# Holding back the loads of x tiles 2 to 15 until the first half of Wv has landed

**Profiler page.** One profiled execution on the slowest core, in us unless ns is written; L12 is line 12 of the kernel. 1 busy time (PEld: TensorE's weight loads), 2 busy tenths in 40 slices (PEclk: granted clock), 3 DMA queues, 4 the chain that ended last, 5 costly groups with the idle time before them and its releaser, 6 DMA issues.

```text
span 848.6 us, 12790 instructions; the slowest of 8 cores (844.7 to 848.6 us)
## 1 busy us (share of the span) xinstructions
PE 805.8 (95%) x3769; PEld 346.3 (41%) x3769; DVE 505.2 (60%) x463; ACT 585.8 (69%) x608; POOL 284.4 (34%) x391
## 2 busy tenths in 40 slices
PE   0899999996999999999999999999999999999996
PEld 0455443442444344334444444444444443444442
DVE  3353679974333356556666675675665576665675
ACT  3254000001998799899888988989898898988744
POOL 3244247466620022622222333223233222342233
PEclk9999999998999999999999999999999999999998
DMA  9684897744300000160301011110102011011122
GB/s 206 143 166 102 123 194 169 135 90 111 125 1 1 1 1 1 51 100 3 74 26 37 26 38 51 38 38 25 39 26 63 25 38 38 25 39 46 42 75 100
DMA packets 61015, 55.81 MB, mean 66 GB/s; under 512 B 48019, under 2 KB 50196, under 8 KB 59924
## 3 DMA queue, kind: packets, MB, share of 16 engines
q1 hardware_dynamic: 54240, 40.41, 18.3%
q0 software_dynamic: 5552, 8.78, 7.1%
q10 hardware_dynamic: 1158, 5.80, 2.3%
HBM read 43.85 MB, written 8.39 MB: 62 GB/s over the span
## 4 chain that ended last, share of the span: by engine, by line
PE 85%; DVE 7%; DMA 4%; issue 1%; ACT 1%; POOL 1%; DVEq 0%; POOLq 0%; ACTq 0%; SPq 0%
PE psA L686 28%; PE psB L705 26%; PE psB L617 8%; PE psB L751 6%; PE psA L617 5%; PE psB L725 5%; PE psB L527 4%; DMA W<-wvt 3%; DMA U<-hr 2%; DVE hr L860 2%; DVE hr L864 2%; DVE rec L861 1%; PE psB L755 1%; PE psA L634 1%; PE psB L529 1%
## 5 line engine op out<-in xcount | busy, mean ns | idle before, releaser
L1089 ACT ACTIVATE xs<-psA 128x1024 bf16<-128x1024 f32 x512 | 515.4, 1024 | 185.6 <-PE psA L686 172.1
L914 DVE RECIPROCAL rec<-psB 64x512 f32<-64x512 f32 x63 | 211.4, 3355 | 184.1 <-PE psB L705 183.2
L686 PE MATMUL psA<-hr,U 128*128 128x512 bf16 x1024 | 306.9, 382 | 9.2 <-POOL hr L379 7.3
L705 PE MATMUL psB<-xs,U 128*128 128x512 bf16 x1024 | 305.6, 380 | 0.0
L705 PEld LDWEIGHTS psB<-xs,U 128*128 128x128 bf16 x1024 | 100.1, 98 | 122.5 <-issue 3.3
L686 PEld LDWEIGHTS psA<-hr,U 128*128 128x128 bf16 x1024 | 89.8, 97 | 146.7 <-issue 63.1
L330 POOL TENSOR_SCALAR vv<-mv 128x1 f32<-128x1 f32 x60 | 13.5, 225 | 326.5 <-DVE mv L845 325.9
L617 PE MATMUL psB<-W,U 128*128 128x512 bf16 x432 | 98.2, 384 | 0.4 <-DVE rec L861 0.4
L617 PE MATMUL psA<-W,U 128*128 128x512 bf16 x336 | 75.1, 379 | 1.7 <-DVE rec L861 1.5
L379 POOL COPY hr<-U 64x512 bf16<-64x512 bf16 x64 | 38.8, 607 | 78.3 <-PE psA L686 69.9
L725 PE MATMUL psB<-W 128*128 128x512 bf16 x192 | 64.9, 379 | 0.0
(11 more groups left out here) (151 smaller groups left out, 618.6 us busy)
## 6 DMA issues: line engine op xcount, KB each, us to landing
xs<-x SPq DMA_DIRECT2D x32, 512.0 KB, 4.5
out<-x1g SPq DMA_DIRECT2D x15, 512.0 KB, 2.7
xs<-wrm ACTq DMA_DIRECT2D x3, 1024.0 KB, 5.8
W<-wvt POOLq DMA_DIRECT2D x2, 1024.0 KB, 25.0
W<-wkpt POOLq DMA_DIRECT2D x1, 2048.0 KB, 26.5
W<-wqpt POOLq DMA_DIRECT2D x1, 2048.0 KB, 20.6
xs<-wim ACTq DMA_DIRECT2D x2, 1024.0 KB, 7.8
hr<-wim SPq DMA_DIRECT2D x2, 1024.0 KB, 4.9
```

What stands on the lines that cost most here:

```text
L686: ins = e.matmul(ps[:, 512 * k:512 * k + 512], U1[:, T * (h // 2) + 128 * kt:T * (h // 2) + 128 * kt + 128], qz[:, QG * (hc % NB):QG * (hc ...
L705: ins = e.matmul(pv, U2[:, o:o + 128], PT[:, 1024 * (i % NB) + 512 * k:1024 * (i % NB) + 512 * k + 512], start=(kt == 0), stop=(kt == NT - 1))
L914: e.reciprocal(rec[o:o + 64, :], pv[l:l + 64, :]).then_inc(v_rc, 1)
L1089: e.activation(slot(PT, i, NB), pss_of(i), AF.Exp, scale=0.125).then_inc(a_exp, 1)
```

**Timings so far.**

| | before |
|---|---|
| median time, us | 850.38 |
| time of the profiled execution, us | 850.45 |
| its span on the slowest core (core 7), us | 848.6 |
| spans of the 8 cores, us | 844.7 to 848.6 |
| busy, us: TensorE / ScalarE / VectorE / GpSimd | 805.8 / 585.8 / 505.2 / 284.4 |
| in 0 to 23 us: TensorE busy, us | 2.02 |
| in 0 to 23 us: mean busy share of the 16 DMA engines | 0.93 |

**Task.**

```python
def ref(x, Wq, Wk, Wv, Wo, w, bias):          # x: [8, 2048, 1024]
    h = layernorm(x)
    q, k, v = h @ Wq.T, h @ Wk.T, h @ Wv.T    # 16 heads of 64
    q, k = rope(q), rope(k)
    att = softmax(q @ k.T / 8)                # per head, over all 2048 rows
    x = x + layernorm((att @ v) @ Wo.T)
    y = real(ifft(fft(layernorm(x)) @ w)) + bias
    return x + layernorm(y)
```

**Modification.** SyncE asks for tiles 0 and 1 of x and for the identity as before. After that it waits until the first half of Wv has landed, and only then asks for tiles 2, 3, 4 and so on, each of the later ones still behind its wait for a free slot.

```diff
         for g in range(NT):
             xload1(g)
             if g == 0:
                 e.dma_start(out=idb[:], in_=id_h[:]).then_inc(d_id, 16)
+            elif g == 1:
+
+                e.wait_ge(d_wv[0], 16)
         for g in range(NT):
             to_rT(g, U1, g)
```

**Forecast.** The first half of Wv was taken to bound the opening; landing 15, flight 5.4 and norm 4.6 us gave 25.0 against 23.46 us, 1.5 us later, hence 851.9 us, between 849.2 and 854.6.

**Outcome.** The kernel needs nearly the same time, 0.45% more.

The kernel takes 854.09 us (median of 6 executions, 853.18 to 855.26), the kernel before 850.36 us beside it (6 executions): a ratio of 1.0045, 95% interval 1.0032 to 1.0058. It is slower by 3.7 us. The profiled execution took 854.15 us, and the spans of its cores lie between 848.7 and 852.4 us. In some executions of the runs further down the cores of one die show a lower granted clock and longer spans; the times, medians and ratios given leave these out.

The account below looks back on a forecast made before the run.

Parts of the forecast that it names:

- TensorE stands still at the first half of Wv until 23 us; taking x out of its way brings the half forward by some 8 us, to about 15 us: Opening load of Wv: without x's traffic its first half needs 11 to 14.5 us, landing at about 15 us.
- Tile 2, now asked for late, stands ahead of the first projection in TensorE's order, and the gain is given back: Opening, after Wv's landing: tile 2's load and norm form a new serial chain, its transpose 1.5 us later than before.
- Its flight beside the second half of Wv takes 5.4 us: Tile 2's load, request to landing, while Wv's second half loads: 5.4 us, against 4.15 us for tile 0 nearly alone.
- From landing to transpose 4.6 us: Tile 2's time from landing to its transpose on TensorE: 4.6 us, taken from tile 1 in the earlier profile.
- The sum, 25.0 us instead of 23.46, and 1.5 us at the end: Start of tile 2's transpose: 15 + 5.4 + 4.6 = 25.0 us against 23.46, 1.5 us later.
- Such a shift reaches the end: After tile 2's transpose TensorE runs almost without a gap, so a shift there should reach the kernel's end.
- The second half of Wv lands about when it did: Opening loads: the second half of Wv should land at about the same time as in the kernel before.
- The other way, a half that lands at 12.5 us and a flight of 4.2 us: Opening, strongest opposite case: TensorE goes on at 21.3 us, kernel time about 848.2 us; chance of faster 0.18.

**Why the prediction was right in its direction and too small.**

The cause of the outcome, shown: the change made the first half of Wv land 6.7 us earlier (15.35 against 22.0 us, means of the eight cores), but tile 2 was asked for only then. Its flight from request to landing, 7.35 to 7.65 us, and its norm of 4.7 us made a serial chain at whose end TensorE transposed tile 2 at 27.7 us instead of 22.5. When the hold began at tile 4 instead, so that tiles 2 and 3 were there when Wv landed, the same wait made the kernel 0.31% faster than before instead of 0.45% slower.

- *TensorE stands still at the first half of Wv until 23 us; taking x out of its way brings the half forward by some 8 us, to about 15 us.* Right. On the core from which it was worked out the landing was 16.1 us, 1.1 us later than said; x's share of the engines' time up to it fell from 52.7% to 26.1%. The more of x was asked for at the start, the later the half landed: at 15.35, 16.65 and 18.6 us with two, three and four tiles, and at 22.0 with no hold (means of the cores).
- *Tile 2, now asked for late, stands ahead of the first projection in TensorE's order, and the gain is given back.* Right, and it accounts for the loss: when tile 4's transpose started TensorE was 4.9 us behind the kernel before (mean of the cores), and the median core ended 4.8 us later. The trace after shows TensorE waiting 13.88 us for tile 2's normalized rows, where it waited for Wv before.
- *Its flight beside the second half of Wv takes 5.4 us.* This is the term that was mis-sized: 7.59 us. The figure was set a little above a flight nearly alone (4.15 us, tile 0's), and no flight beside Wv stood behind it. The trace before had some: the seven loads of x asked for between 1.6 and 23 us took 7.7 us in the median from request to landing, some of them behind one another in their queue. With the second half of Wv kept back until tile 2 had landed, the flight was 3.8 to 4.4 us, so with the change as it is the second half of Wv costs tile 2 some 3.4 us. In those 7.6 us Wv's queue had 57% of the engines' time and x's 52.5%. Of the 1.28 MB that x's queue moved, tile 2 is 0.52 MB; the rest went to the tiles asked for behind it, and what these add to the flight was not tested. The Trainium skill, "DMA: Bandwidth & Descriptors", section "Queues, rings and completion order", says that each DMA engine goes round between the queues that have work for it, packet by packet. The trace agrees as far as it shows: beside 343 packets of x, 665 of Wv moved in the time of tile 2's flight, so tile 2 did not go ahead of Wv's queued packets.
- *From landing to transpose 4.6 us.* Right: 4.7 us.
- *The sum, 25.0 us instead of 23.46, and 1.5 us at the end.* The same sum with the measured terms is 16.1 + 7.6 + 4.7 and some tenths for the request and the hand-overs, 28.6 us. So the delay on that core was 5.1 and not 1.5 us. The time of 854.09 us lay in the range of 849.2 to 854.6, near its upper end.
- *Such a shift reaches the end.* Right. With TensorE alone made to wait, loads as before, tile 2's transpose started 8.6 us later (mean of the cores), and the kernel took 8.7 us more (ratio 1.0103, interval 1.0079 to 1.0127). In the five kernels that order these first loads and waits otherwise than the kernel before, the median core's span moved with the start of tile 4's transpose (-2.7 to +8.0 us), within 0.2 us in the profiled executions and within 0.5 us over all executions of the four that shared a chip. A single core need not follow: on core 7, in the profiled executions, tile 4's transpose came 4.2 us later with the change and the span grew by 1.7 us. The time of the slowest core rose less with the change, 3.7 us against 4.8 for the median core. In the profiled execution of before the cores lie 3.9 us apart and the slowest stands 3.35 us above the median, in that of after 3.7 and 2.35. What spreads them was not tested.
- *The second half of Wv lands about when it did.* Wrong, but TensorE did not wait for it: it landed at 24.4 us instead of 30.8 (means of the cores), and lay unused until about 36.
- *The other way, a half that lands at 12.5 us and a flight of 4.2 us.* The flight is to be had, by keeping the second half of Wv back, but not for nothing: the first half landed at 14.6 us and TensorE went on at 23.6, still 1.1 us later than before, the second half landed at 34.3 us instead of 24.4 (means of the cores), TensorE waited for it, and the kernel took 854.36 us (ratio 1.0064). Three loads, two halves of Wv and tile 2, share the same engines, and TensorE needs all three.

**What to carry to other kernels.**

Before a load is held back to let a more urgent one through, count which of the held tiles the consumer needs first after the urgent one lands: the first of those puts its whole latency behind the landing, here 7.6 us of flight and 4.7 us of norm. With tile 2 asked for early and tile 3 still held, tile 3 took its place, and the kernel was 0.56% slower than before. Holding only what comes after both kept the gain; two tiles made the difference between 0.45% slower and 0.31% faster. The Trainium skill, "DMA: Bandwidth & Descriptors", section "Rules for kernel authors", advises to ask early and wait late; the runs agree for tiles 2 and 3 (asked for early, 846.22 us) and not for tiles 4 and on, whose later request was what made the first half of Wv land sooner, at 18.6 instead of 22.0 us.

**What was not expected of the hardware.**

A wait in the middle of TensorE's opening cost more than its own length. With tiles 0 to 2 asked for at the start and the hold from tile 3 (853.77 us, ratio 1.0056), TensorE on core 0 waited 7.64 us after its first projection. The granted clock was 0.71 over that wait and 0.50, which is 1.2 GHz, over the projection behind it, whose eight matmuls took 3.41 instead of 1.73 us. The first projection itself is slow on every core of the six kernels (2.84 to 3.62 us in the timeline, where a later one takes 1.89); here a second one was slow. Behind a wait of 2.03 us, in the run with the second half of Wv kept back, the records show this on core 0 (start and end, length, PE, PEld, DVE, ACT and POOL busy, then PEclk, the granted clock, DMA share and GB/s):

```profile
33.90:36.10 2.20, 2.20 (x9) 0.91 (x10) 0.00 (x0) 0.00 (x0) 0.00 (x0) 0.77 0.00 0
36.20:39.10 2.90, 2.90 (x10) 1.05 (x8) 0.00 (x0) 2.15 (x2) 0.00 (x0) 0.60 0.00 0
39.20:40.70 1.50, 1.50 (x8) 0.68 (x7) 0.00 (x0) 1.47 (x2) 0.00 (x0) 1.00 0.72 238
```

With the hold from tile 4 a wait of 1.30 us on core 7 was followed by eight matmuls in 1.89 us of the timeline, as any later eight. Other cores of the same two runs lie closer together: with the second half of Wv kept back, core 2 waited 1.96 us and the next eight took 1.89 us; with the hold from tile 4, core 6 waited 2.08 us and the next eight took 2.76 us, at a granted clock of 0.67 (as 0.77 and 0.60, a mean over parts at 1.2 and at 2.4 GHz). So a gap that comes after TensorE has begun can cost its length and a slow stretch behind it. What decides between the two was not tested.
